# Attention on one core: the products with V in two blocks of 256 queries

## The edit

Each call of `weigh` now multiplies one half of the 512 queries. The first half comes behind two column scores and one row tile, the second behind all scores of the block. The waits stand ahead of the first half, the signal behind the second.

```diff
-            def weigh(U, par, s, first):
-
-                pe.wait_ge(sem("exp_done"), U * (TT * REP) + REP * (s + 1))
-                if s == 0:
-                    pe.wait_ge(sem("vs_done"), U + 1)
-                    if not first:
-                        pe.wait_ge(sem("ot_done"), U)
+            def weigh(U, par, s, first, half):
+
+                if half == 0:
+                    pe.wait_ge(sem("exp_done"), U * (TT * REP) + REP * (s + 1))
+                    if s == 0:
+                        pe.wait_ge(sem("vs_done"), U + 1)
+                        if not first:
+                            pe.wait_ge(sem("ot_done"), U)
+                qs = slice(DIM // 2 * half, DIM // 2 * half + DIM // 2)
                 for j in range(REP):
                     at = 32 * HEAD_AT[j]
-                    ins = pe.matmul(PS[at:at + 32, 6], VS[:, par, s], PR[:, s % 2, j], start=(s == 0),
-                                    stop=(s == TT - 1), tile_position=(0, at))
-                ins.then_inc(sem("pv_done"), 1)
+                    ins = pe.matmul(PS[at:at + 32, 6, qs], VS[:, par, s], PR[:, s % 2, j, qs],
+                                    start=(s == 0 and half == 0), stop=(s == TT - 1 and half == 1),
+                                    skip_group_check=True, tile_position=(0, at))
+                if half == 1:
+                    ins.then_inc(sem("pv_done"), 1)
 ...
                     rows(0, 0)
                     rows(0, 1)
                     cols(1)
+                    weigh(U, par, s, first, 0)
                     cols(2)
                     rows(1, 0)
                     cols(3)
                     rows(1, 1)
-                    weigh(U, par, s, first)
+                    weigh(U, par, s, first, 1)
```

## The program it belongs to

```python
q = q.reshape(b, s, N_HEADS, HEAD_DIM).transpose(0, 2, 1, 3)
k = jnp.repeat(k, N_REP, axis=1)          # N_REP = 4
v = jnp.repeat(v, N_REP, axis=1)
scores = jnp.einsum('bhqd,bhkd->bhqk', q, k) / np.sqrt(HEAD_DIM)
attn = jax.nn.softmax(scores, axis=-1)
out = jnp.einsum('bhqk,bhkd->bhqd', attn, v)
```

## Baseline

| | before |
|---|---|
| time, median of 3 runs (lowest to highest) | 789.16 us (788.87 to 792.87) |
| the profiled execution: its own time, its span | 788.97 us, 787.2 us |
| TensorE matmul busy | 695.6 us (88%) |
| VectorE busy | 614.2 us (78%) |
| ScalarE busy | 394.6 us (50%) |

### Profiler output for the unedited kernel

One profiled execution on the slowest core, in us unless ns is written; L12 is line 12 of the kernel. 1 busy time (PEld: TensorE's weight loads), 2 busy tenths in 40 slices (PEclk: granted clock), 3 DMA queues, 4 the chain that ended last, 5 costly groups with the idle time before them and its releaser, 6 DMA issues.

```text
span 787.2 us, 10362 instructions
## 1 busy us (share of the span) xinstructions
PE 695.6 (88%) x3658; PEld 413.8 (53%) x3658; DVE 614.2 (78%) x855; ACT 394.6 (50%) x754; POOL 170.3 (22%) x158
## 2 busy tenths in 40 slices
PE   3989999999999984999999999999999988768776
PEld 2767777878788841333333333333333334456654
DVE  6898878257767864599898999999999851889973
ACT  2432232012321330298887888878888777323222
POOL 3442321121301320122030202020200000334442
PEclk9998999999999965599999999999999999877778
DMA  9613434012000489010101000000000000000001
GB/s 302 140 53 95 107 94 118 17 57 77 1 0 1 122 107 134 23 27 15 24 7 25 18 22 21 22 22 22 22 22 22 2 2 1 0 1 0 15 35 59
DMA packets 18619, 36.46 MB, mean 46 GB/s; under 512 B 4364, under 2 KB 5676, under 8 KB 18060
## 3 DMA queue, kind: packets, MB, share of 16 engines
q1 hardware_dynamic: 18572, 35.84, 18.8%
HBM read 23.39 MB, written 2.10 MB: 32 GB/s over the span
## 4 chain that ended last, share of the span: by engine, by line
PE 50%; DVE 21%; ACT 11%; issue 7%; DMA 4%; POOL 3%; SPq 2%; POOLq 0%; DVEq 0%
PE PS L1308 15%; PE PS L1295 14%; ACT sb_PR L720 8%; PE PS L1144 4%; PE PS L1146 4%; PE PS L1145 4%; DMA sb_KS<-sb_KP 3%; DVE sb_W2F L874 2%; DVE sb_MX L998 2%; DVE sb_XN L820 2%; PE PS L1333 2%; PE PS L1276 2%; PE PS L1334 2%; DVE sb_XE L1079 1%; DVE sb_N L865 1%
## 5 line engine op out<-in xcount | busy, mean ns | idle before, releaser
L998 DVE TENSOR_REDUCE sb_MX<-PS 128x1 f32<-128x1024 f32 x256 | 301.3, 1219 | 49.1 <-PE PS L1276 48.9
L720 ACT ACTIVATE sb_PR<-PS 128x512 f32<-128x512 f32 x512 | 265.9, 604 | 55.5 <-PE PS L1295 54.7
L1276 PE MATMUL PS<-sb_KS,sb_QS 48*128 48x512 f32 x480 | 186.9, 474 | 10.0 <-DMA sb_KS<-sb_KP 9.5
L1295 PE MATMUL PS<-sb_QS,sb_KS 50*128 50x512 f32 x480 | 172.6, 446 | 18.4 <-ACT sb_PR L720 9.4
L1295 PEld LDWEIGHTS PS<-sb_QS,sb_KS 50*128 50x128 f32 x480 | 77.6, 184 | 151.5 <-ACT sb_PR L720 130.7
L1308 PE MATMUL PS<-sb_PR,sb_VS 128*32 128x512 f32 x1024 | 137.2, 608 | 1.2
L1276 PEld LDWEIGHTS PS<-sb_KS,sb_QS 48*128 48x128 f32 x480 | 80.5, 189 | 23.3 <-issue 10.4
L1144 PE MATMUL PS<-sb_XNH,sb_WH 128*128 128x512 f32 x176 | 70.5, 400 | 7.0 <-POOL sb_WL L444 5.6
L1145 PE MATMUL PS<-sb_XNL,sb_WH 128*128 128x512 f32 x176 | 69.5, 395 | 0.0
L1146 PE MATMUL PS<-sb_XNH,sb_WL 128*128 128x512 f32 x176 | 69.3, 394 | 0.0
L444 POOL TENSOR_TENSOR sb_WL<-sb_WF,sb_WH 128x1024 fp32r<-128x1024 f32 x11 | 26.1, 2376 | 76.1 <-ACT sb_WH L584 76.1
(11 more groups left out here) (189 smaller groups left out, 1066.0 us busy)
## 6 DMA issues: line engine op xcount, KB each, us to landing
sb_QS<-sb_QP SPq DMA_DIRECT2D x96, 64.0 KB, 2.2
sb_P<-in_p SPq DMA_DIRECT2D x22, 256.0 KB, 2.8
sb_S<-in_s SPq DMA_DIRECT2D x22, 256.0 KB, 4.2
sb_KS<-sb_KP SPq DMA_DIRECT2D x6, 512.0 KB, 16.7
sb_S<-in_s SPq DMA_DIRECT2D x44, 64.0 KB, 2.4
sb_X<-in_x SPq DMA_DIRECT2D x4, 512.0 KB, 9.0
out<-sb_ZO SPq DMA_DIRECT2D x8, 256.0 KB, 2.0
sb_RAW<-in_wqkv SPq DMA_DIRECT2D x6, 256.0 KB, 4.6
```

The lines of the kernel that those rows point to most:

```text
L720: act.activation(PR[:, s % 2, j], PS[:, key_bank(key_turn(U, s, j))], ACT.Exp, scale=float(HD) ** -0.5).then_inc(sem("exp_done"), 1)
L998: dve.tensor_reduce(MX[:, par, i % LANES, i // LANES:i // LANES + 1], PS[:, b:b + 2], mybir.AxisListType.XY, ALU.max).then_inc(sem("max_do ...
L1276: ins = pe.matmul(PS[:, b + c], QS[at:at + SROWS, slot, j, P * qt:P * qt + P], keys(n < MAXT if isinstance(n, int) else False, g)[at:at + ...
L1295: pe.matmul(PS[:, key_bank(turn)], keys(U == 0, U & (KVH - 1))[at:at + MROWS, P * s:P * s + P], QS[at:at + MROWS, U & (RING - 1), HEAD_AT[ ...
```

## Expected

A once-per-block chain of about 2.60 us was taken as the bound, falling to 2.40 to 2.45. Seven times 0.2 less 0.6 gives 0.8 us per unit, 11 over fourteen, 1 to 2 for the last two: 777 us, between 768 and 788.

## Timing with the edit

New time over old: 1.0098, so slower.

| | before | after |
|---|---|---|
| median (lowest to highest) | 789.35 us (786.28 to 793.08), 10 runs | 799.89 us (794.72 to 819.51), 10 runs |
| ratio of the undisturbed runs | | 1.0098, interval 1.0067 to 1.013 |
| the profiled execution: its own time, its span | 788.97 us, 787.2 us | 806.68 us, 804.9 us |

The change made the kernel about 1% slower; 777 us were forecast. The profiled execution after stands some 10 us above what the ratio says, most of it because TensorE's granted clock stayed at 0.50 in it until about 361 us, and the ratio leaves out this execution and the three others above 805 us. A second trace of the same kernel, with a span of 797.6 us, serves for what happens ahead of the units and behind them; inside the units the two traces agree.

A forecast was written before the change was run, and what follows sets the result against it.

The forecast's parts named there:

- The pace of a block: Per block of 128 keys: moving half the products cuts the block from about 2.60 us to 2.40 to 2.45.
- its wait for a free bank: In each block, TensorE waits 0.42 us for the exponential's bank before the last column score; moved products fill it.
- 2.18 for TensorE's work: Per block, TensorE's own work as a new limit: 2.60 less 0.42 is 2.18 us.
- 0.15 to 0.25 for the halving: Per block, estimated TensorE addition: eight 256-column products instead of four of 512, one more score-product change, 0.15 to 0.25 us.
- The rival with 798 us: Halved products cost TensorE 0.4 us more per block, pace stays 2.60, copy's wait remains: about 798 us; slower: chance 0.13.
- The wait for the copy: Once per eight-block unit, moved first products wait for ScalarE's copy of the last result; that block costs about 0.6 us more.
- a unit gains 0.8 us; fourteen full units give 11 us: Per unit of eight blocks: seven times 0.2 less 0.6 gives 0.8 us; over fourteen full units, 11 us.
- a gain of 1 to 2 us: Last two units, beyond the fourteen full ones: together 1 to 2 us gained.

## Afterwards

### Why the prediction was wrong

Forecast were 777 us in a range of 768 to 788; the kernel went from 789.35 to 799.89 us by the medians, 1.0% slower by the ratio. The chain that was to be cut was cut, but what the cut frees was given back in three places, and it was less than forecast.

- The pace of a block. The forecast let TensorE fill its wait for a free bank with half of the products and put a block at 2.40 to 2.45 us instead of 2.60 (its own terms, 2.18 for TensorE's work and 0.15 to 0.25 for the halving, add up to 2.33 to 2.43). That was right in kind: TensorE alone is the chain now, with two score pairs of 0.42 and 0.23 us and products of 0.57 us, twice. It makes 2.46 us, so seven blocks give 1.0 us per unit and not 1.4. The rival with 798 us, halved products that use up the gain, hit the time but not the cause: the products themselves add 0.15 us per block (2 times 0.57 against 0.99), all that halving brings 0.28 (2.46 less 2.18), not 0.4.
- The wait for the copy. The forecast said that the first products of a unit, moved ahead, would meet ScalarE's copy of the last result and cost 0.6 us. They did, with 0.8 us: 3.49 us for that block against 2.68. An ordinary unit therefore gained 0.2 us (21.2 to 21.0) and not 0.8.
- **The step that failed is "a unit gains 0.8 us; fourteen full units give 11 us".** Both of its terms were too favourable by the amounts above, and it took all units for alike and VectorE's spare time for free. In six of the fourteen units VectorE also tests and merges a block of queries for a projection that runs alongside. Before, it had 0.25 us of idle time in each block for that, and these units were only 0.1 us longer. After, a block leaves it 0.1 us (2.46 less 2.36), the wait for the copy idles it for 1.14 us, and the test, which now began behind an addition of GpSimd, took 1.37 us instead of 0.54. These units went from 21.3 to 22.2 us. In all, fourteen units were 3.4 us longer (298.7 to 302.1 us), where 11 less were forecast. Of the 14.4 us between the two, the pace makes roughly 5.6 (fourteen times 0.4), the copy 2.8 (fourteen times 0.2) and the side work 6.5 (six units that are now 1.2 us longer than ordinary ones instead of 0.1).
- The clock at both ends, which the forecast did not look at: it gave the last two units a gain of 1 to 2 us, and the stretches outside the fourteen units took 7.0 us more. In the first unit TensorE's granted clock was 0.50, the 1.2 GHz level, and came back later with split products: in the second trace of the changed kernel between 340 and 350 us instead of near 334, and the first copy came 3.8 us later. Behind the last copy it fell to 0.50 once more, for 6.8 us from about 662 us on; at half the clock that is worth up to 3.4 us by estimate, and this stretch was 3.2 us longer. The estimate is loose: two kernels without that fall differ by 2.5 us in the same stretch (132.7 and 135.2 us).

The main cause of the loss is the once-per-unit wait for the copy, on a kernel in which VectorE has next to no time to spare after the change. This was shown: with the copy put ahead of the exponential, and all else as changed, the fourteen units fell from 302.1 to 288.0 us and the kernel to 782.69 us, 0.9912 of the time before (0.9857 to 0.9967). Of these 14.1 us, 10.4 are the wait itself (0.74 us in every unit), and 3.7 come from the six long units, in which the move also put VectorE's test ahead of the addition. Without the 7.0 us at the two ends the change would still have lost 3.4 us; without the wait it gains. With VectorE's test made on one column instead of 512, and the copy left where it was, the six long units went from 22.2 to 21.4 us and the kernel to 792.7 us. With both, it took 777.63 us, 0.9865 of the time before. That this is the time that was forecast is luck: it is what the change gives after two of its losses are taken out.

That the split of the first unit holds the clock down rests on few traces. With the products of the first and the last unit whole, the first copy stood at 353.7 us, as in the first trace of the kernel before (353.3); with a split first unit it stood at 357.0 to 364.2 us in four traces. In two traces the clock rose for a while ahead of 330 us already: there the first copy stood at 351.7 us in the kernel before and at 353.7 us with a split first unit. Why the clock comes back later stays open. So does the late fall. It showed in every trace in which split units waited for a copy behind the exponential, also where the last unit was whole, and in none without such a wait; what in the wait brings it was not tried.

VectorE's test ended each time just behind an operation of GpSimd that it had begun behind. In the kernel before, in the changed kernel and in the one with the copy moved ahead it lasted 0.54, 1.37 and 0.75 us, and ended 0.28, 0.29 and 0.28 us behind the end of that operation. The Trainium skill, "SBUF — State Buffer", section "Who interferes with whom", says that VectorE and GpSimd share one pair of ports, that a one-source operation of VectorE in a two-port mode blocks against GpSimd, and that whichever was issued first holds the pair for its whole instruction. The three times agree with that; in which mode the test ran no run shows.

### What to carry to other kernels

When work is moved ahead in an engine's order, all that it waits for moves with it: look for the wait that ends last in the first round of each loop, not only in an ordinary round, and move its producer ahead too (here one copy ahead of one exponential was worth 14 us over fourteen units). When the pacing wait is cut, count the side work of the engine that paces next over a whole unit, longest unit included: idle time that carried it for nothing before is gone. A gain per round is multiplied only by the rounds that are alike.

### What the runs showed of the hardware that was not expected

- Four matmuls of 512 columns in four column groups (eight records) take 0.99 us of the chain; the two halves of 256 columns take 0.57 us each, 0.15 us more in sum. Each return from them to the scores costs 0.42 us for the first pair against 0.23 for the next.
- A test on VectorE over 128 by 512 elements varied between 0.54, 0.75 and 1.37 us with nothing changed but its place beside GpSimd's operations; it ended 0.28 to 0.29 us behind the operation of GpSimd that it began behind. The profile counts the whole of it as busy time of VectorE, so part of VectorE's busy time can be waiting.
- TensorE's granted clock stayed at 0.50 while its records showed it busy for all of 10 us in the window from 330 to 340 us, in the second trace of the changed kernel, and in the first trace until about 361 us. In the same window of the kernel before, with 9.88 us busy, it came back near 334 us.
